# A graph network on one core: offsets fetched at the head of a step, and the order of DVE's work in the first edge pass

### What does this kernel compute?

```python
# layer 0: the first pass
x_j = node_features[col]
m = jnp.einsum('ei,ej,ijh->eh', x_j, edge_attr_e3nn, W_msg_tp) * norm_msg_tp
m = jax.nn.silu(m)
m = m @ W_msg_lin * norm_lin
agg = jax.ops.segment_sum(m, row, num_segments=n_nodes)
...
# layer 1 (run twice) and layer 2: the copying passes
agg = jax.ops.segment_sum(x[src], dst, num_segments=n)
...
agg = jax.ops.segment_sum(h[row] * norm[:, None], col, num_segments=n)
```

### What was edited?

In `copy_pass` and `first_pass` the call of `fetch` leaves `gather`, where it stood behind gather's waits, and becomes the first entry of the step, with gather's lag. In `first_pass` DVE's order changes from product, mask, total, fold to product, total, mask, fold. All lags, buffers and data stay.

```diff
@@ copy_pass, TensorE @@
                 done(pe, masks, (G.n - RG + 1) * 2)
                 pe.sem_inc(W.pe_go, 1)
-                O.fetch(pe, G)
                 for t in range(SB):
...
-            run_groups(pe, ([(0, turn)] if counts else []) + [(LAG, gather), (LAG + SLAG, scatter)])
+            run_groups(pe, [(LAG, lambda G: O.fetch(pe, G))] + ([(0, turn)] if counts else []) + [(LAG, gather), (LAG + SLAG, scatter)])
@@ first_pass, TensorE @@
                 done(pe, masks, G.n)
                 pe.sem_inc(W.pe_go, 1)
-                O.fetch(pe, G)
                 for t in range(SB):
...
-            run_groups(pe, [(0, lambda G: turn(G, 0)), (3, multiply), (1, gather), (1 + SLAG, lambda G: scatter(G, 0)),
+            run_groups(pe, [(1, lambda G: O.fetch(pe, G)), (0, lambda G: turn(G, 0)), (3, multiply), (1, gather), (1 + SLAG, lambda G: scatter(G, 0)),
                             (0, lambda G: turn(G, 1)), (2, turn_x), (1 + SLAG, lambda G: scatter(G, 1))])
@@ first_pass, DVE @@
-            run_groups(v, [(3, product), (1, mask), (3, total), (1, fold)])
+            run_groups(v, [(3, product), (3, total), (1, mask), (1, fold)])
```

### What does the profiler show before the change?

One profiled execution on the slowest core, in us unless ns is written; L12 is line 12 of the kernel. 1 busy time (PEld: TensorE's weight loads), 2 busy tenths in 40 slices (PEclk: granted clock), 3 DMA queues, 4 the chain that ended last, 5 costly groups with the idle time before them and its releaser, 6 DMA issues. The chain is left out here.

```text
span 21039.9 us, 498873 instructions
## 1 busy us (share of the span) xinstructions
PE 16362.3 (78%) x142295; PEld 13039.4 (62%) x142302; DVE 14280.2 (68%) x25629; ACT 7833.8 (37%) x14131; POOL 10371.7 (49%) x9351
## 2 busy tenths in 40 slices
PE   2211111138888889999989999999999989999998
PEld 1110110137777779989989986666666886666665
DVE  6766666645555566667777776666666558888887
ACT  1776777723333334442323322222222441111111
POOL 1777777742222222322323336666666446666665
PEclk9555555569999999999999999999999999999999
DMA  5222222224444434445545555555555554444443
GB/s 171 81 77 78 77 78 78 75 75 124 126 125 125 125 93 134 133 129 117 126 103 126 125 120 144 144 145 145 145 145 144 98 97 119 120 120 120 119 119 100
DMA packets 4636501, 2444.57 MB, mean 116 GB/s; under 512 B 4048080, under 2 KB 4106400, under 8 KB 4635632
## 3 DMA queue, kind: packets, MB, share of 16 engines
q1 hardware_dynamic: 4509554, 2225.89, 40.4%
q0 software_dynamic: 100000, 205.00, 2.5%
q10 hardware_dynamic: 26718, 11.43, 0.2%
HBM read 1679.57 MB, written 761.96 MB: 116 GB/s over the span
## 5 line engine op out<-in xcount | busy, mean ns | idle before, releaser
L1323 DVE TENSOR_TENSOR e_prod<-e_w,e_z 128x640 f32<-128x640 f32 x3552 | 2922.2, 823 | 1809.3 <-PE e_w L1288 1809.2
L617 POOL DMA_INDIRECT edge_rows<-rows,place x3125 | 3027.9, 969 | 1111.0 <-issue 1073.5
L1402 POOL TENSOR_TENSOR e_prod<-e_prod 128x640 f32<-128x640 f32 x1776 | 2590.3, 1459 | 1945.4 <-DVE e_prod L1323 1945.4
L555 PE MATMUL counter_ps<-ones_b,ident_b 128*128 128x325 bf16 x3125 | 722.4, 415 | 3152.7 <-DVE ones_b L498 3054.2
L1288 PE MATMUL e_w<-w,e_hT 49*128 49x320 f32 x14208 | 2881.2, 482 | 20.5 <-DVE e_prod L1323 9.8
L863 PE MATMUL e_acc<-e_outer,e_ohlo 128*128 128x64 f32 (+1 forms) x21312 | 2600.4, 275 | 0.5 <-POOL e_outer L937 0.2
L877 DVE TENSOR_TENSOR e_masked<-e_gps,e_rows 128x512 f32<-128x512 f32 x2664 | 1814.1, 692 | 1130.9 <-PE e_gps L852 1130.7
L555 PEld LDWEIGHTS counter_ps<-ones_b,ident_b 128*128 128x128 bf16 x3125 | 400.4, 132 | 3475.3 <-DVE ones_b L498 3111.1
L863 PEld LDWEIGHTS e_acc<-e_outer,e_ohlo 128*128 128x128 f32 x21312 | 2486.1, 192 | 1.1 <-issue 0.9
L937 POOL TENSOR_TENSOR e_outer<-e_rows,e_msg 128x512 f32<-128x512 fp8e4 x1332 | 1405.5, 1055 | 2113.4 <-DVE e_msg L885 2113.4
L1386 ACT ACTIVATE e_hT<-e_misc 128x512 f32<-128x512 f32 x888 | 530.2, 597 | 4719.8 <-PE e_misc L1271 4719.8
(11 more groups left out here) (265 smaller groups left out, 25312.3 us busy)
## 6 DMA issues: line engine op xcount, KB each, us to landing
e_ohT<-turned_targets SPq DMA_DIRECT2D x888, 512.0 KB, 4.4
e_rows<-edge_rows SPq DMA_DIRECT2D x1776, 144.0 KB, 2.9
turned_targets<-e_ohT SPq DMA_DIRECT2D x444, 512.0 KB, 3.0
e_half<-turned_sources SPq DMA_DIRECT2D x888, 256.0 KB, 2.8
e_rows<-edge_rows SPq DMA_DIRECT2D x444, 304.0 KB, 3.6
e_rows<-edge_rows SPq DMA_DIRECT2D x444, 272.0 KB, 3.0
turned_sources<-e_half SPq DMA_DIRECT2D x444, 256.0 KB, 2.7
e_attrs<-edge_rows SPq DMA_DIRECT2D x444, 256.0 KB, 3.2
```

Of the source, the lines that this page charges most:

```text
L617: pool.indirect_dma_start(K.rows_d, bass.IndirectOffsetOnAxis(place[:, s, k:k + 1], axis=0), rows[:, s, k, :], None).then_inc(scattered[s] ...
L1323: v.tensor_tensor(prod[:, G.k % R2, 2 * i:2 * i + 2, :].rearrange("p t (j q) -> p t j q", j=NJ), w_ps[:, :, 0:WN].rearrange("p t (j q) -> ...
L1402: nc.gpsimd.tensor_tensor(a[:, :, :, 0:half], a[:, :, :, 0:half], a[:, :, :, half:NQ], ALU.add).then_inc(halved, 1)
```

### How fast was the old version?

| what | us |
|---|---|
| time, median of 3 (21030.99 to 21035.66) | 21034.53 |
| the profiled execution, its own time | 21041.74 |
| span of its profile | 21039.9 |
| PE busy / DVE busy / ACT busy in the span | 16362.3 / 14280.2 / 7833.8 |
| first pass: from its first `product` to its last | 4533.8 to 7507.1 |
| counting copying pass: from its first `turn` to its last | 7650.9 to 9450.3 |
| PE idle in 7000:7100 (first pass, 15 steps), by line | 11.4 at L1024, 4.3 at L1035 |
| ACT: L1126 `message`, L1121 `copy_x`, mean of one | 0.310, 0.269 |
| granted TensorE clock in 5400:7200 | 1.00 |

### What was predicted before the run?

The prediction took TensorE's own work to bound the first pass after the change, at about 5.75 us a step. Its terms summed as 21034.5 - 425 - 55 = 20555 us, with a range of 20440 to 20700.

### Faster or slower?

The edit saved 3.3% of the run time.

| | us |
|---|---|
| before, median of 8 (21030.99 to 21041.01) | 21036.04 |
| after, median of 8 (20339.19 to 20351.98) | 20348.77 |
| difference | 687.3 less |
| ratio, 95% interval | 0.9673, [0.9663, 0.9684] |
| span of the profile after | 20340.4 |

The gain is 687 us where 480 were forecast.

A forecast was written before the change was run, and what follows sets the result against it.

The forecast's parts named there:

- the wait for ScalarE's copy: First pass: TensorE waits for ScalarE's copy before the turn; the next turn then follows the scatter, worth 0.75 us a step.
- the gap before the gather: First pass: the fetch at the head takes away most of the 0.22 us of issue idle before the gather.
- 55 us in the counting pass: Counting copying pass: of 0.18 us a step idle before the gather, about 0.12 x 444 = 55 us goes.
- The mechanism: First pass: total runs during the gather, message ends earlier, and ScalarE's second-half copy starts about 0.9 us earlier.
- the order of the parts: First pass 425 us less, counting copying pass about 55 us less, other two copying passes nothing.
- the zero in the other two copying passes: Other two copying passes: the fetch already follows the scatter, so moving it gains nothing.
- the new bound of the first pass: First pass: the step goes from 6.71 us to about 5.75, bound by TensorE's own work.
- One side condition: First pass, DVE: mask comes at most 0.1 to 0.2 us later, and nothing waits for it at once.

### Why the direction was right and the size too small

**The main cause.** In the first pass one loop set the step: gather, mask, total, message, ScalarE's copy of the second half of the turn, the next turn, multiply, gather. Total needs nothing of the gather, but DVE took it behind mask, which waits for the gather. With total first, and nothing else changed, the kernel took 20621.3 us against 21033.67: 412 of the 687 us. With DVE's order kept and ScalarE's message taken last instead, behind that copy, it took 20636.86 us, so it was the loop through that copy and not DVE's load. After the change TensorE waits 4.6 us for that copy in the whole pass, before it was 339.8.

**The two fetches add to it.** The fetch is a register load on TensorE's sequencer, and no matmul behind it is issued until it is done: in a stretch of 419 steps of the counting copying pass before, the gather starts 0.15 to 0.21 us after the end of the load, whether the load took 0.84 or 1.4 us. In the first pass it stood between multiply and gather; moved alone to the head it gave 159 us (20874.97 us). In the copying passes it gave 131 us alone (20902.45 us), all in the pass that counts. The load's length in a stretch of that pass, before (first fence: min/median/max in ns) and after (second):

```profile
L718 PEldq TENSOR_LOAD <-e_offs x420: 835/1177/1401, 7701.3 to 9399.7; - x140
```

```profile
L718 PEldq TENSOR_LOAD <-e_offs x426: 835/847/1336, 7101.1 to 8697.6; - x142
```

**Where the forecast failed: the size of three terms.** The forecast was 480 us: 0.75 us of a step for the wait for ScalarE's copy and 0.21 for the gap before the gather, together 425 us, and 55 us in the counting pass. The mechanism, the loop, the order of the parts and the zero in the other two copying passes held. So did the new bound of the first pass: in 5400:6900 after the change TensorE is shown busy for all of the 1500 us, before for 1518.8 of the 1800 in 5400:7200. One side condition was off at no cost. Mask was to come 0.1 to 0.2 us later; it starts 2.53 us behind the gather's start instead of 2.15, and TensorE waits for nothing of it.

1. The wait for ScalarE was put at 0.75 us of a step, from the end of the scatter (7050.66) to the turn (7051.41). It is 0.92 in that step, and 0.92 is also what a step lost on the mean there with DVE's order alone changed. The printed end of a matmul group lies behind the point at which the next group can start: after the change the scatter starts at 6045.63, the turn at 6046.52, 0.89 later, though the scatter's row says 1.06. From the same start before, 7049.60, the turn could have started at 7050.49. The weight loads of that step in the trace of before said so:

```profile
7051.38 0.24 PEld L1024 LDWEIGHTS e_turn<-e_ident,e_rows 128*128 128x128 fp8e4 x4 [0.92 <-issue]
7051.41 0.38 PE L1024 MATMUL e_turn<-e_ident,e_rows 128*128 128x128 bf16 x4 [0.76 <-ACT e_ohT L1116]
```

The Trainium skill, page "Perfetto Trace Analysis", section "Tensor Engine Instruction (MATMUL, LD_WEIGHTS)", says that the end of a matmul is computed from its size and not observed. The trace agrees: the same eight matmuls carry 1.06 us and are followed at 0.89.

2. The gap before the gather of the first pass was put at "most of 0.22", the idle time of one step. The mean idle time, 4.3 us in 15 steps, is already 0.29. Over 435 steps each, multiply's start to the gather's start is 1.45 us on the mean before and 1.09 after: 0.36. From the scatters to the turns behind them, the place of the wait for ScalarE, the mean step lost 0.897 us (2.766 to 1.869, both halves together). With 0.357 for the gap these are the 1.25 us by which the mean step fell, where 0.96 were forecast: 1.25 x 444 = 555 us instead of 425.

3. In the counting pass 0.12 us of a step were forecast (55 us) and 0.31 measured (137 us). The forecast took the idle time before the gather, 0.18 us a step, less what would stay exposed. Timeline of TensorE there before (first fence) and after (second):

```profile
9003.62 0.61 PE L834 MATMUL e_turn<-e_ident,e_rows 128*128 128x128 bf16 x8
9004.07 1.65 PE L852 MATMUL e_gps<-tab_parts,e_half 128*128 x24
9005.56 1.95 PE L863 MATMUL e_acc<-e_outer,e_ohlo 128*128 128x68 f32 x16
9007.35 0.61 PE L834 MATMUL e_turn<-e_ident,e_rows 128*128 128x128 bf16 x8
9008.37 1.66 PE L852 MATMUL e_gps<-tab_parts,e_half 128*128 x24 [0.41 <-issue]
9009.86 1.95 PE L863 MATMUL e_acc<-e_outer,e_ohlo 128*128 128x68 f32 x16
9011.65 0.61 PE L834 MATMUL e_turn<-e_ident,e_rows 128*128 128x128 bf16 x8
```

```profile
8216.55 1.95 PE L862 MATMUL e_acc<-e_outer,e_ohlo 128*128 128x68 f32 x16
8218.83 0.61 PE L834 MATMUL e_turn<-e_ident,e_rows 128*128 128x128 bf16 x8 [0.33 <-issue]
8219.27 1.50 PE L851 MATMUL e_gps<-tab_parts,e_half 128*128 x24
8220.61 1.95 PE L862 MATMUL e_acc<-e_outer,e_ohlo 128*128 128x68 f32 x16
8222.40 0.61 PE L834 MATMUL e_turn<-e_ident,e_rows 128*128 128x128 bf16 x8
```

The gap is larger than its idle column. Turn to gather, start to start, takes 0.45 and 1.02 us in these two steps before, 0.77 on the mean of 419, and 0.45 after: 0.33 us a step gone, and not 0.18. The turn's printed length of 0.61 us hides the first 0.16 us of each gap.

A second part is in no idle column at all. A gather of 24 matmuls right behind the register load takes 1.49 us from its start to the scatter's (9004.07 to 9005.56), with the load out of the way mostly 1.34 (8219.27 to 8220.61). The difference is at the gather's start. In the step at 9008.37 the second and third matmul start 129 ns behind the one before, the fourth 64 ns, and all others 55 or 56; in the step at 8219.27 all of them start 55 or 56 ns apart. What makes the first ones late is not shown. The first four matmuls of each, before (first fence, timeline of 9008.30:9008.70) and after (second, 8219.26:8219.45):

```profile
9008.37 0.54 PE L852 MATMUL e_gps<-tab_parts,e_half 128*128 x4 [0.41 <-issue]
```

```profile
8219.27 0.39 PE L851 MATMUL e_gps<-tab_parts,e_half 128*128 x4
```

On the mean of over 400 steps each, the gather's start to the scatter's falls from 1.49 to 1.37 us. An engine whose matmuls come a little late is shown as busy, since each matmul is drawn for 0.22 us. Against these two parts the register load at the head costs something: scatter to turn takes 2.28 us instead of 1.79 in the step shown and 1.94 on the mean, 0.15 more. So 0.33 + 0.12 - 0.15 = 0.30 us of a step in this stretch. The Trainium skill, page "TensorE: Matmul & The Clock Gate", section "Wait — 56ns, not 53.3ns?", gives 55 to 56 ns between warm matmuls of 128 columns (warm: at the higher of the two clock levels). The trace agrees for all but the first few matmuls of a gather, at a granted clock of 1.00 in both stretches.

**The range.** It reached 145 us above the centre and 115 below. All three terms erred on the same side, so they added instead of cancelling: 129 us in the first pass and 82 in the counting pass. What they share is that idle time was read from printed ends of matmuls, which are later than the point at which the next group can start. In the counting pass the late matmuls, in no idle column, add to it. The gap of the first pass was also read from one step instead of the mean.

### What carries over to other kernels?

When work is in a loop over engines, look for the operation in an in-order queue that needs nothing of what the one ahead of it waits for, and take it first; the loop may be cut equally well on another engine. To size a wait of TensorE, use the mean distance from start to start over many steps, and compare groups of equal work in the same way: the matmuls' idle column leaves out both the tail of the group before and matmuls that are issued late. In this kernel a register load for dynamic addresses cost least at the head of the step, ahead of its waits and behind the queued scatter; which of the two matters more was not separated.

### What did the runs show that had not been expected?

- One register load of 9 offsets from SBUF holds TensorE's sequencer for 0.84 us (median 0.842 of 149 in the first pass before, 0.835 to 0.849). That is more than half of the 1.34 us that a gather of 24 matmuls needs in the counting pass. The forecast had priced it by the gap it left.
- Behind such a load the first matmuls of a gather do not come at the usual distance of 56 ns: two distances of mostly 121 to 130 ns and one of 64 come first, 0.15 us more in all, and the trace shows the engine as busy in them.
- In the counting pass the same load had a median of 1.18 us before and 1.20 behind the turn, but 0.85 at the head. In the other passes it was 0.84 to 0.85 in either place. What lengthens it there is open.
- Placing the load some 2 us ahead of its gather (start 8201.9, gather 8203.85) gave 131 us in the counting pass; placed behind the turn, ahead of gather's wait for the masks, it gave 51.
